# A four-layer graph network on one core: degrees from row-form column sums, bias before scaling, batch norm in compact form

## The diff under test

Four things are done.

1. The degrees. Before, 16 products, each with a 128x128 block of the adjacency as weights and one column of ones moving, gave 512 degrees in column form. After, four products with 32 columns of ones as weights and a 128x512 slab of the adjacency moving give partial sums in row form, each in another 32 partitions of one bank (`degree_rows`, between the third and the fourth column block of the aggregation). ACT copies them to SBUF (`copy_rows`), and four products with those rows as weights and a column of 1/32 moving add the partial sums and turn them into column form (`degree_columns`, after the aggregation).
2. The bias is added by DVE straight from PSUM, ahead of the scaling (`bias_lin`, now two operations of 128x512), and ACT scales in place afterwards.
3. The last product of the degree factor, 128x4, is done by POOL behind its power, no longer by DVE.
4. In the batch norm the channels lie on the partitions (128x2 in place of 128x256 copies). A product of ones and diagonal blocks spreads scale and shift over the partitions at the end.

```
-                i.then_inc(c_scaled.sem, 1)     # ACT scaled each half from PSUM, then DVE added dis * bias
+            # ACT
+            for q in range(2):
+                act.wait_ge(*c_biased.upto(g, q + 1))
+                for t in (2 * q, 2 * q + 1):
+                    i = nc.scalar.activation(c_hs[:, t, :], c_hs[:, t, :], ACT.Copy, scale=c_dis[:, par, t:t + 1])
+            i.then_inc(c_hs_ok.sem, 1)
+            def copy_rows(g, par):
+                act.wait_ge(*c_row_sum.upto(g, 1))
+                nc.scalar.activation(row_buf[:, :], bank[1][:, :], ACT.Copy).then_inc(c_row_ok.sem, 1)
-            first_pass(act, [(-1, scale_o), (0, scale_lin), (1, copy_hT), (-1, square), (2, norm)])
+            first_pass(act, [(-1, scale_o), (0, scale_lin), (1, copy_hT), (-1, square), (2, norm), (1, copy_rows)])
+            # POOL, in degree_power
+                nc.gpsimd.tensor_tensor(c_dis[:, par, :], c_deg[:, 3, :], c_deg[:, 2, :], ALU.mult).then_inc(c_dis_ok.sem, 1)
+            # DVE
             def bias_lin(g, par):
+                for q in range(2):
+                    dve.wait_ge(*c_lin.upto(g, q + 1))
+                    nc.vector.tensor_tensor(c_hs[:, 2 * q:2 * q + 2, :], pair[1][:, q, :].rearrange("p (b d) -> p b d", d=D),
+                                            b0_s[:, None, :].broadcast_to([P, 2, D]), ALU.add).then_inc(c_biased.sem, 1)
+            # PE
+            def degree_rows(g, par):
+                for k in range(T):
+                    i = nc.tensor.matmul(bank[1][k * ROW_LOW:(k + 1) * ROW_LOW, :], ones[:, 0:ROW_LOW], c_at[:, par, k, :],
+                                         start=True, stop=True)
+                i.then_inc(c_row_sum.sem, 1)
+            def degree_columns(g):
+                pe.wait_ge(*c_row_ok.upto(g, 1))
+                for t in range(T):
+                    i = nc.tensor.matmul(bank[0][:, t:t + 1], row_buf[:, t * P:(t + 1) * P], row_part[:, :], start=True, stop=True)
+                i.then_inc(c_deg_sum.sem, 1)
-                    if t and (not isinstance(g.loop, int) or g.below(G - 1)):
-                        for u in ((0,), (1,), (2, 3))[t - 1]:
-                            degree(g.plus(1), 1 - par, u)
+                    if t == T - 2 and more:
+                        degree_rows(g.plus(1), 1 - par)
+                if more:
+                    degree_columns(g.plus(1))
...
+            # batch norm, power of 128x2 in place of 128x256
-            nc.gpsimd.tensor_tensor(bn_t[:, 3, :], bn_t[:, 2, :], minus_half[:, :], ALU.pow).then_inc(bn_pow.sem, 1)
+            power(bn_c[:, 3, :], bn_c[:, 2, :], K).then_inc(bn_pow.sem, 1)
...
+            for n, src in enumerate((power_, bn_c[:, 4, :])):
+                for k in range(K):
+                    i = nc.vector.tensor_scalar(diag[:, n * K + k, :], ident[:, :], src[:, k:k + 1], None, ALU.mult)
+            # PE: nc.tensor.matmul(obank, ones, diag); then DVE copies the bank to bn_rows (scale and shift)
```

More of the change, by code:

```diff
@@ L134, in gnn_stack @@
         c_dis = sb("c_dis", P, 2, T)
-        bn_scale = sb("bn_scale", P, D)
-        bn_shift = sb("bn_shift", P, D)
+        bn_rows = sb("bn_rows", P, 2, D)
+        bn_scale, bn_shift = (bn_rows[:, i, :] for i in range(2))
+        bn_c = sb("bn_c", P, 7, K)
+        bnw_s, bnb_s = bn_c[:, 5, :], bn_c[:, 6, :]
+        row_part = sb("row_part", P, 1)
         ln = {s: {n: sb(f"{s}_{n}", P, T, w) for n, w in (("st", 6), ("mv", 2), ("ve", 1), ("rs", 1), ("sh", 1))}
@@ L161, in gnn_stack @@
         rden1 = sb("rden1", P, K, N)
-        b0_s, bnw_s, bnb_s = (rden1[:, i // 2, i % 2 * D:(i % 2 + 1) * D] for i in range(3))
+        b0_s = rden1[:, 0, 0:D]
         x_mid = sb("x_mid", P, T, D)
@@ L205, in gnn_stack @@
         c_h, c_hT, c_hs = a_h, a_hT, a_xbo
-        sum_o, sum_sq, bn_t = b_h, aggT[:, :, :].rearrange("p k (b d) -> p (k b) d", d=D), x3
+        sum_o, sum_sq = b_h, aggT[:, :, :].rearrange("p k (b d) -> p (k b) d", d=D)
         pair = [ctx.enter_context(nc.psum_tensor(f"pair{i}", [P, 2, N], f32)) for i in range(2)]
@@ L214, in gnn_stack @@
         weights_in = signal("weights_in", n_loads, 16)
-        consts = signal("consts", 15)
+        consts = signal("consts", 16)
         setup = signal("setup", 11)
@@ L229, in gnn_stack @@
         c_lin = signal("c_lin", 2)
-        c_scaled = signal("c_scaled", 2)
+        c_biased = signal("c_biased", 2)
+        c_row_sum = signal("c_row_sum")
+        c_row_ok = signal("c_row_ok")
         c_hs_ok = signal("c_hs_ok")
@@ L239, in gnn_stack @@
         c_sums = signal("c_sums", 2)
-        bn_steps = signal("bn_steps", 6)
+        bn_steps = signal("bn_steps", 9)
+        bn_spread = signal("bn_spread")
         bn_pow = signal("bn_pow", 1)
@@ L343, in _ @@
                 sp.dma_start(s, w.rearrange("(k p) n -> p k n", p=P)).then_inc(weights_in.sem, 16)
-            for v, s in ((b0, b0_s), (bo, bo_s), (b2, b2_s), (bn_w, bnw_s), (bn_b, bnb_s)):
+            for v, s in ((b0, b0_s), (bo, bo_s), (b2, b2_s)):
                 sp.dma_start(s[:, :], bcast(v, D)).then_inc(weights_in.sem, 16)
+            for v, s in ((bn_w, bnw_s), (bn_b, bnb_s)):
+                sp.dma_start(s[:, :], v).then_inc(weights_in.sem, 16)
             sp.dma_start(resw_s[:, :], bcast(res_w, 1)).then_inc(weights_in.sem, 16)
@@ L452, in _ @@
                                     pattern=[[-1, P]], channel_multiplier=1).then_inc(consts.sem, 1)
-            pool.wait_ge(consts.sem, 15)
+            nc.gpsimd.memset(row_part[:, :], 1.0 / ROW_LOW).then_inc(consts.sem, 1)
+            pool.wait_ge(consts.sem, 16)
             def power(out_ap, in_ap, n):
@@ L476, in degree_power @@
                 power(c_deg[:, 3, :], c_deg[:, 1, :], T).then_inc(c_pow.sem, 1)
+                pool.wait_ge(*c_deg_in.upto(g, 2))
+                pool.wait_ge(*c_pow.upto(g, 1))
+                nc.gpsimd.tensor_tensor(c_dis[:, par, :], c_deg[:, 3, :], c_deg[:, 2, :], ALU.mult).then_inc(c_dis_ok.sem, 1)
             first_pass(pool, [(-1, add_o), (-1, add_sq), (2, lambda g, par: rstd("c", g)), (1, degree_power)])
             pool.wait_ge(bn_steps.sem, 4)
-            nc.gpsimd.tensor_tensor(bn_t[:, 3, :], bn_t[:, 2, :], minus_half[:, :], ALU.pow).then_inc(bn_pow.sem, 1)
+            power(bn_c[:, 3, :], bn_c[:, 2, :], K).then_inc(bn_pow.sem, 1)
             def a_bias(g):
@@ L564, in scale_lin @@
                 act.wait_ge(*c_dis_ok.upto(g, 1))
-                if not first(g):
[L567 to L572, removed]
-                    i.then_inc(c_scaled.sem, 1)
-            first_pass(act, [(-1, scale_o), (0, scale_lin), (1, copy_hT), (-1, square), (2, norm)])
+                for q in range(2):
[5 more added lines that the diff above has]
+                act.wait_ge(*c_row_sum.upto(g, 1))
+                if not first(g):
+                    act.wait_ge(*c_deg_sum.upto(g, 0))
+                nc.scalar.activation(row_buf[:, :], bank[1][:, :], ACT.Copy).then_inc(c_row_ok.sem, 1)
+            first_pass(act, [(-1, scale_o), (0, scale_lin), (1, copy_hT), (-1, square), (2, norm), (1, copy_rows)])
             def a_take(g, u, dst, func=ACT.Copy, **more):
@@ L691, in _ @@
             dve.wait_ge(weights_in.sem, n_loads * 16)
-            dve.wait_ge(consts.sem, 15)
+            dve.wait_ge(consts.sem, 16)
             nc.vector.tensor_scalar(eps_ident[:, :], ident[:, :], eps_s[:, 0:1], None, ALU.mult).then_inc(setup.sem, 1)
@@ L757, in degrees @@
                 dve.wait_ge(*c_deg_sum.upto(g, 1))
+                if not first(g):
+                    dve.wait_ge(*c_dis_ok.upto(g, 0))
                 nc.vector.tensor_scalar(c_deg[:, 0, :], bank[0][:, 0:T], 0.0, None, ALU.is_equal).then_inc(c_deg_in.sem, 1)
@@ L761, in degrees @@
                 nc.vector.tensor_tensor(c_deg[:, 1, :], bank[0][:, 0:T], c_deg[:, 0, :], ALU.add).then_inc(c_deg_ok.sem, 1)
-                dve.wait_ge(*c_pow.upto(g, 1))
-                dve.wait_ge(*c_deg_in.upto(g, 2))
-                nc.vector.tensor_tensor(c_dis[:, par, :], c_deg[:, 3, :], c_deg[:, 2, :], ALU.mult).then_inc(c_dis_ok.sem, 1)
             def residual(g, par):
@@ L773, in bias_lin @@
             def bias_lin(g, par):
+                if not first(g):
+                    dve.wait_ge(*c_agg.upto(g, 0))
                 for q in range(2):
[L775 to L779, removed]
+                    dve.wait_ge(*c_lin.upto(g, q + 1))
+                    nc.vector.tensor_tensor(c_hs[:, 2 * q:2 * q + 2, :], pair[1][:, q, :].rearrange("p (b d) -> p b d", d=D),
+                                            b0_s[:, None, :].broadcast_to([P, 2, D]), ALU.add).then_inc(c_biased.sem, 1)
             first_pass(dve, [(0, bias_lin), (1, residual), (1, eye), (2, c_stats), (2, lambda g, par: shift("c", g)),
@@ L786, in _ @@
             rows = 1.0 / (G * N)
-            mean, var = bn_t[:, 0, :], bn_t[:, 2, :]
-            nc.vector.tensor_scalar(mean, obank[:, 0:D], rows, None, ALU.mult).then_inc(bn_steps.sem, 1)
```

(59 more changed lines are left out.)

## The computation

```
# layer 0, h = max(layernorm(x), 0)
A = adj + eye
deg = A.sum(axis=-1)
dis = deg ** (-0.5); dis = where(isinf(dis), 0, dis)
A_hat = dis[:, :, None] * A * dis[:, None, :]
h_lin = einsum('bnd,hd->bnh', h, W) + b
out = einsum('bmn,bnh->bmh', A_hat, h_lin)
mean, var = mean and variance of every channel over all 32 * 512 nodes
out = (out - mean) * rsqrt(var + 1e-5) * bn_weight + bn_bias
x = x + relu(out) + res_weight * h
# layer 1: masked softmax attention, 8 heads
# layer 2: adjacency sum, 256 -> 1024 -> 256 with RMS norm and SiLU
# layer 3: graph attention, 4 heads
```

## The kernel as it stood

| what | value |
|---|---|
| profiled execution | 4504.39 us |
| its span | 4502.6 us |
| mean granted TensorE clock | 0.947 |
| PE busy | 4090.1 us (91%) |
| DVE busy | 3204.7 us (71%) |
| ACT busy | 1993.7 us (44%) |
| POOL busy | 1531.0 us (34%) |
| PE busy between 100 and 200 us (first pass) | 88.74 us of 100 |
| PE busy between 580 and 620 us (end of first pass) | 16.73 us of 40 |
| granted clock between 100 and 200 us | 1.00 |
| granted clock between 620 and 700 us | 0.59 |

### Profiler output for the unedited kernel

How to read it: one execution, slowest core, us unless ns; L and a number is a source line. 1 busy time by engine, 2 the same in 40 slices (tenths; PEclk the granted TensorE clock), 3 DMA queues, 4 the chain that set the end, 5 groups by cost and what they waited for, 6 DMA issues and landing times.

```text
span 4502.6 us, 58005 instructions
## 1 busy us (share of the span) xinstructions
PE 4090.1 (91%) x19152; PEld 2715.1 (60%) x19152; DVE 3204.7 (71%) x5210; ACT 1993.7 (44%) x3041; POOL 1531.0 (34%) x820
## 2 busy tenths in 40 slices
PE   6888836899999999999999999999999999999986
PEld 5777722466656666655666556566665656666555
DVE  4545526677878878777887778777787777777753
ACT  3444413444444444444444444444444444444430
POOL 3444451333333333333333333333333333333320
PEclk9999967999999999999999999999999999999996
DMA  5444413222222222211222222222222222222100
GB/s 162 155 146 152 145 46 84 58 60 61 61 61 61 61 61 61 61 51 52 57 63 55 56 56 58 57 59 61 61 61 61 61 61 61 61 61 61 43 15 10
DMA packets 226144, 308.03 MB, mean 68 GB/s; under 512 B 25888, under 2 KB 127392, under 8 KB 226080
## 3 DMA queue, kind: packets, MB, share of 16 engines
q1 hardware_dynamic: 226080, 307.20, 25.0%
HBM read 155.59 MB, written 50.33 MB: 46 GB/s over the span
## 4 chain that ended last, share of the span: by engine, by line
PE 66%; DVE 12%; issue 11%; POOL 5%; DMA 2%; ACT 2%; SPq 1%; DVEq 0%; POOLq 0%; ACTq 0%
PE obank L1206 10%; PE bank L1328 10%; PE bank L1247 9%; PE pair L1190 6%; PE bank L1234 5%; PE pair L1144 5%; PE bank L1274 5%; PE bank L1293 3%; DVE minus_max L858 2%; PE pair L1133 2%; PE pair L1167 2%; DMA out<-x 2%; PE bank L1301 1%; PE bank L1319 1%; POOL aggT L472 1%
## 5 line engine op out<-in xcount | busy, mean ns | idle before, releaser
L507 POOL TENSOR_TENSOR pT<-pT,node_edge 128x1024 f32<-128x1024 f32 x256 | 579.0, 2265 | 702.0 <-ACT pT L581 702.0
L581 ACT ACTIVATE pT<-pair 128x1024 f32<-128x1024 f32 x512 | 510.6, 1026 | 396.0 <-PE obank L1206 276.1
L858 DVE TENSOR_REDUCE minus_max<-pair 128x2 f32<-128x1024 f32 x512 | 605.3, 1218 | 110.8 <-PE pair L1167 107.0
L1328 PEld LDWEIGHTS bank<-v,p3T 128*128 128x128 f32 x4096 | 514.5, 201 | 69.6 <-issue 38.6
L1328 PE MATMUL bank<-v,p3T 128*128 128x65 f32 x4096 | 516.5, 284 | 18.8 <-DVE p3T L999 18.8
L456 POOL TENSOR_TENSOR d_rs<-d_ve,minus_half 128x4 f32<-128x4 f32 x32 | 32.2, 1006 | 1422.8 <-DVE d_ve L732 1422.8
L1206 PE MATMUL obank<-pT,v 128*64 128x512 f32 x2048 | 506.0, 615 | 9.3 <-POOL pT L507 4.8
L1247 PE MATMUL bank<-aggT,w_s 128*128 128x512 f32 x1024 | 485.1, 601 | 1.3 <-issue 0.7
L1274 PE MATMUL bank<-w_s,hid 128*128 128x256 f32 x2048 | 476.2, 386 | 0.0
L848 DVE TENSOR_TENSOR pT<-pT,node_edge 128x1024 f32<-128x1024 f32 x256 | 409.1, 1598 | 85.0 <-ACT pT L581 83.5
L1274 PEld LDWEIGHTS bank<-w_s,hid 128*128 128x128 f32 x2048 | 380.4, 190 | 79.9 <-issue 32.9
(11 more groups left out here) (168 smaller groups left out, 6739.9 us busy)
## 6 DMA issues: line engine op xcount, KB each, us to landing
pT<-in_adjT SPq DMA_DIRECT2D x32, 1024.0 KB, 5.8
a_at<-in_adjT SPq DMA_DIRECT2D x32, 1024.0 KB, 7.3
q_parts<-high_parts SPq DMA_DIRECT2D x256, 128.0 KB, 2.4
k_parts<-high_parts SPq DMA_DIRECT2D x256, 128.0 KB, 6.3
b_at<-in_adjT SPq DMA_DIRECT2D x32, 1024.0 KB, 6.8
hid<-in_x SPq DMA_DIRECT2D x32, 512.0 KB, 4.5
x_res<-hid SPq DMA_DIRECT2D x32, 512.0 KB, 3.2
pre_bn<-hsq SPq DMA_DIRECT2D x32, 512.0 KB, 5.5
```

Source lines behind the costliest of these rows:

```text
L507: nc.gpsimd.tensor_tensor(half, half, node_edge[:, 0:2, :], ALU.mult).then_inc(a_masked[0].sem, 1)
L581: nc.scalar.activation(dst, pair[p][:, :, :], func, **more).then_inc(a_copied[p].sem, 1)
L858: nc.vector.tensor_reduce(minus_max[:, t, 2 * two_heads:2 * two_heads + 2], pair[p][:, :, :], AX.X, ALU.max, negate=True).then_inc(a_copie ...
L1328: i = nc.tensor.matmul(dst[:, t * w:(t + 1) * w], p3T[:, k, t * P:(t + 1) * P], v3[:, k * H3 + h, :], start=k == 0, stop=k == T - 1)
```

## A guess before measuring

The end was taken as set by the first pass's steps (TensorE and one wait) and the serial batch norm. Steps 56 us plus batch norm 39 us gave 95, taken as 88: 4434 us, between 4398 and 4476.

## Measured

Run time went down by 2.7%.

The kernel takes 4395.78 us (median of four runs, 4386.27 to 4408.98) against 4516.81 us before: a ratio of 0.9729, with a 95% interval of 0.9692 to 0.9766. The gain is 121 us, where 88 were forecast. The forecast counted from 4522.16 us, the median of three runs of the kernel before; a fourth run brought it to 4516.81. Counted from 4522.16 the lower bound allowed a gain of 124 us, so it is the time, and not the gain, that leaves the range.

The account below looks back on a forecast made before the run.

Parts of the forecast that it names:

- both places of the gain: The first pass's steps, bound by TensorE and one wait, and the serial batch norm between passes: 56 and 39 us.
- the gain of a step: In the first pass, each step gets 1.8 us shorter; 31 x 1.8 = 56 us.
- a copy by ACT: In each step, ACT copies the row sums in time, or nearly, under the fourth block; 0.2 us taken off.
- the price of the new row sums: In each step, eight row-sum instructions overlap two at a time and not four, taking 2.0 us.
- The batch norm: Between the passes, POOL's power of 41.25 us on 128x256 shrinks with the shape; the stage saves about 39 us.
- The additions: In the batch norm, diagonal blocks, spreading product and copy add an estimated 2 to 3 us.
- DVE's shorter operations: In the batch norm, shorter DVE operations give back 1 to 2 us.
- The degree term as a whole: On TensorE, 3.7 us of degree products give way to 2.0 and 0.9; about 0.8 us saved a step.
- The wait of the aggregation: In each step, the 2.2 us wait falls to 0.6 to 1.3 with the factor product on POOL, saving about 1.2.
- The feared collision of DVE's bias with POOL's add: In the steps, DVE's bias waits for POOL's add; part of the 4560 us case, chance of slower 0.02.
- collisions that did not come: Some of the 95 us gain may return as collisions of DVE and POOL, so 88 is taken.

## Afterwards

### Why the prediction fell short

**The main cause of the outcome is three gains on the path that add up:** the batch norm stage fell from 50.6 to 12.9 us, and each of the 31 steps from the first to the last graph of the first pass fell from 17.24 to 15.07 us: 1.31 us because the aggregation waits for its input 0.85 us in place of 2.17, and 0.86 us because the degree sums are cheaper. That is 37.7 + 31 x 2.17 = 105 us of the 110.6 us by which the second pass starts earlier in the trace. Each part was also run alone or taken back alone: the compact batch norm alone gave 34 us (4475.12 against 4508.90) with a stage of 12.9 us; the change with the old degree products took 4437.42 us and has steps of 15.93 us; the change with the old scaling, bias and factor took 4444.53 us and has steps of 16.31 us where the clock is full.

**The forecast of 4434 us, with 4398 as its lower bound, was too slow:** 4395.78 us were measured. It had both places of the gain right. It sized the gain of a step at 1.8 us (0.8 from the degree products, less 0.2 for a copy by ACT, and 1.2 from the wait), where the usual step gained 2.17. The step that failed is the price of the new row sums, 2.0 us for what took 1.07; other misreadings hid most of that error, and the clock was left out.

**The batch norm, forecast at 39 us: right.** It gave 37.7. The additions (diagonal blocks, spreading product, copy) took 0.88 + 2.08 + 0.69 us, 3.7 together, a little over the 2 to 3 forecast. The products that sum over the nodes, which had no term, hold 6.99 us in place of 6.17, up to the first operation of DVE. DVE's shorter operations gave back 1.7, within the 1 to 2 forecast.

**The row sums, forecast at 2.0 us because two instructions of one product would let only two groups overlap: this step failed.** They take 1.07 us. The trace shows four of the eight instructions starting together at 308.53 us and four at 309.0: one on each group, then the second of each. With the same products in two groups the kernel took 1.91 us for them, in one group 3.62. The Trainium skill, TensorEngine Tiling (Array Packing), section Theoretical Speedup, gives up to four times where the small dimension is at most 32; the runs agree with 3.62 / 1.07 = 3.4 times. The term was read from attention products that alternate between two groups (0.25 us each) and have no third or fourth group; for two groups the 2.0 us are about right (1.91), for four they are not.

**The degree term as a whole was less wrong than its row part.** Forecast were 3.7 us removed, 2.0 + 0.9 added and 0.2 for the copy, 0.6 in all; measured were 0.86. Three other entries took back what the row sums had won. The old products, from the start of each stretch to the start of what follows, held only 0.81 + 0.81 + 1.70 = 3.32 us of a step: their instructions begin under the end of the matmuls ahead of them, and busy time, 0.117 us each, counts that overlap as theirs. The new ones hold 0.99 us (308.53 to 309.52) and 0.91 (311.88 to 312.79). And the fourth block of the aggregation, 1.81 us when something follows it at once, holds 1.99 when the column products have to wait, and then comes the wait of 0.36 for ACT's copy: 3.32 - 0.99 - 0.91 - 0.18 - 0.36 = 0.88, the 0.86 of the steps but for rounding. The wait comes from the order on ACT: the normalisation of the graph after next runs from 309.27 to 311.35 us and the copy stands behind it, while the sums had been ready since about 309.6. With two groups, whose sums come 0.84 us later, the copy still followed the normalisation at once and the wait was gone.

**The wait of the aggregation for its scaled and biased input, forecast to fall by 1.2 us: right in mechanism, short by 0.1.** It fell by 1.32. (The wait before was read as 56.4 us over 25 steps; the rows hold 26 aggregations, which is 2.17 us each.) The reason given was that a 128x4 product on DVE sits out POOL's add for 2.3 us. With that product alone back on DVE it took 2.31 us again and ended with POOL's add, the wait was 1.85 us, and the usual step 0.99 us longer. The feared collision of DVE's bias with POOL's add did not happen: the bias took 0.69 us in the middle of an add of 2.37. It reads PSUM and one SBUF tile. The Trainium skill, SBUF — State Buffer, section Who interferes with whom, says that a DVE instruction with at most one SBUF input, outside the perf modes that use both ports, does not contend with GpSimd; by that rule the trace agrees, and the two-input 128x4 product shows the other side of it.

**The clock was in no term.** In the kernel before, two of 31 steps lasted 18.92 us and not 17.24. In such steps the first matmuls behind the wait of about 2 us run slow (5.41 us where 3.72 is usual), at the lower of the two levels, 1.2 GHz, for a while. The kernel after has no such step. How often they come is not fixed: five in the first pass with the compact batch norm alone and the same steps otherwise. The wait is what brings them: putting only the factor back on DVE, which raises the wait from 0.85 to 1.85 us, gave 12 such steps of 31. They came more often where the rest of the step was shorter and the wait stayed: with the old scaling in the kernel after, about 20 of 31 steps had it and the first pass lost 23 us. That the shorter step is the reason is read from one trace of each kernel and not shown by a run of its own. In the three kernels with a wait of 0.85 us that were tried beside the kernel after (old degrees, two groups, one group), none had it behind the first step. For this change it is worth two steps of 1.7 us, 3 us, but it makes the parts worth more together: taking the old scaling, bias and factor back costs 61 us by steps and 59 by time, not the 38 that the usual step says (16.31 - 15.07, times 31).

**The sum.** Steps: 71 us measured from the first to the last (17.37 - 15.08 on average, times 31), where 56 were forecast; 15 us are missing there. Of these about 8 are the degree term (0.86 for 0.6 us a step), 3 the wait (1.31 for 1.2), and 4 the slow steps that went away, with the shorter first and last step. Another 7 us were taken off for collisions that did not come. The stage gave 1.3 us less than forecast. The edges of the first pass gave 1.9. The second pass of the profiled execution was 7.6 us shorter, and the medians differ by 3 us more than the spans do. 15 + 7 - 1.3 + 1.9 + 7.6 + 3 = 33 us, which is 121 - 88. About a third of it, the last two terms, is scatter. Executions of one and the same kernel lie 60 us apart: with the compact batch norm alone the shortest took 4447.05 us at a mean granted clock of 0.956, the longest 4508.27 us at 0.939. A lower bound 36 us under the forecast left little room for steps that were 15 us off, and on which side of the bound the time fell, 2.2 us below it, was chance.

What stays open: why the granted clock of the second pass differs between executions of the same work. It stood at 1.2 GHz for 421 us of the second pass in the trace of the kernel after, and for 435 us with the old degree products put back, whose second pass was 14.6 us longer. This, and the uncertainty of some 26 us, can cover the distance between the 54 us that the old degree products cost by the timed ratios and the 28 us that they cost in the first pass; no run separates the two.

### What to carry to other kernels

Price a wait by what stands in the way of its releaser, not by the size of the releaser: a product of 128x4 took 2.3 us on DVE while an add of POOL ran, and 0.20 us on POOL. Moving it to the engine that had just produced its input made the usual step 0.99 us shorter, a little more than the reshaped matmuls did (0.86 us). Per-channel work of a serial stage belongs on the partitions: the same power took 41.25 us on 128x256 and 0.71 on 128x2. When a step is shortened and a wait in it stays, look at the granted clock step by step: a wait that cost only itself before can begin to cost clock as well.

### What the runs showed of the hardware that was not expected

- An f32 product with 32 columns of weights, put on four groups of columns, overlaps nearly fully although each is two instructions: eight instructions of 512 columns in 1.07 us, 1.91 in two groups, 3.62 in one.
- The granted clock fell in the matmuls behind waits of about 2 us, in some steps and not in others. The mean granted clock from 60 to 500 us was 0.99 before (waits of 2.17 us in steps of 17.24), 0.94 with the same wait in steps of 16.31, 0.96 with waits of 1.85 us in steps of 16.06, and 1.00 wherever the wait was 0.85 us, even in steps of 17.27 us.
- POOL's power costs by the column: (41.25 - 0.71) / 254 = 0.16 us for each column of 128.
